# Cross attentions of a decoder: a second, transposed set of scores with the maxima added on TensorE

**Profiler page.** How to read it: one execution, slowest core, us unless ns; L and a number is a source line. 1 busy time by engine, 2 the same in 40 slices (tenths; PEclk the granted TensorE clock), 3 DMA queues, 4 the chain that set the end, 5 groups by cost and what they waited for, 6 DMA issues and landing times.

```text
span 317.4 us, 5033 instructions; the slowest of 8 cores (310.7 to 317.4 us)
## 1 busy us (share of the span) xinstructions
PE 259.9 (82%) x1893; PEld 200.2 (63%) x1893; DVE 189.8 (60%) x542; ACT 130.7 (41%) x270; POOL 74.3 (23%) x76
## 2 busy tenths in 40 slices
PE   0789889886897898998758869976997995999793
PEld 0656673664884887555647553665885785799572
DVE  1458648756359924794556468737647949924233
ACT  2453554663334540162654413636365354500320
POOL 3000069100562401000100062010004629901000
PEclk9999999999699799999979999999988886565887
DMA  7999400000000001100000000100000000000000
GB/s 160 341 307 306 137 1 0 2 0 2 0 0 2 0 2 23 81 0 2 0 0 2 2 1 0 68 2 0 1 0 0 2 0 3 0 0 1 2 0 17
DMA packets 3728, 11.64 MB, mean 37 GB/s; under 512 B 756, under 2 KB 1780, under 8 KB 3320
## 3 DMA queue, kind: packets, MB, share of 16 engines
q1 hardware_dynamic: 3272, 10.96, 11.2%
q10 hardware_dynamic: 432, 0.37, 0.4%
HBM read 11.19 MB, written 0.13 MB: 36 GB/s over the span
## 4 chain that ended last, share of the span: by engine, by line
PE 49%; DVE 15%; ACT 13%; issue 11%; DMA 4%; POOL 3%; DVEq 3%; SPq 1%; POOLq 0%; ACTq 0%
PE PSA L593 8%; PE PSA L672 7%; DMA W<-in_w 4%; PE PSA L717 3%; PE PSA L1132 3%; PE PSA L869 2%; PE PSA L728 2%; DVE PH L1539 2%; DVE MX L1537 2%; ACT KM L1210 2%; ACT L1199 2%; POOL RSTD L470 2%; PE PSA L914 2%; PE PSA L737 2%; PE PSA L1078 1%
## 5 line engine op out<-in xcount | busy, mean ns | idle before, releaser
L593 PE MATMUL PSA<-ONES 128*128 128x128 f32 x430 | 64.8, 309 | 3.8 <-DVE HIST L1967 3.6
L593 PEld LDWEIGHTS PSA<-ONES 128*128 128x128 f32 x430 | 61.8, 225 | 5.4 <-issue 4.5
L470 POOL TENSOR_TENSOR RSTD<-VEPS,HALF 128x2 f32<-128x2 f32 x14 | 9.8, 699 | 176.4 <-DVE VEPS L1491 176.4
L672 PE MATMUL PSA<-KM,QN 128*128 128x512 f32 x64 | 30.9, 607 | 3.3 <-DVE PH L1539 1.0
L1220 ACT ACTIVATE PH<-PH 128x1024 f32<-128x1024 f32 x16 | 17.0, 1060 | 21.5 <-DVE PH L1530 15.2
L1203 ACT ACTIVATE XNT<-PSA 128x256 f32<-128x256 f32 x9 | 3.5, 384 | 54.2 <-PE PSA L604 54.2
L672 PEld LDWEIGHTS PSA<-KM,QN 128*128 128x128 f32 x64 | 11.2, 189 | 17.0 <-issue 9.1
L1537 DVE TENSOR_REDUCE MX<-PSA 128x8 f32<-128x1024 f32 x16 | 19.4, 1212 | 1.1 <-PE PSA L681 0.8
L1539 DVE TENSOR_TENSOR PH<-PSA,MX 128x1024 f32<-128x1024 f32 x16 | 19.6, 1224 | 0.6
L1199 ACT ACT_TABLE_LOAD x14 | 18.0, 1283 | 2.4 <-issue 2.2
L717 PE MATMUL PSA<-K,PH 128*128 128x128 f32 x128 | 16.4, 276 | 1.0 <-ACT PH L1220 1.0
(11 more groups left out here) (351 smaller groups left out, 527.0 us busy)
## 6 DMA issues: line engine op xcount, KB each, us to landing
W<-in_w SPq DMA_DIRECT2D x1, 2048.0 KB, 19.4
W<-in_w SPq DMA_DIRECT2D x1, 1412.0 KB, 24.0
ROWS<-in_rows SPq DMA_DIRECT2D x1, 1232.0 KB, 13.5
W<-in_w SPq DMA_DIRECT2D x2, 512.0 KB, 22.5
W<-in_w SPq DMA_DIRECT2D x1, 768.0 KB, 11.6
W<-in_w SPq DMA_DIRECT2D x3, 256.0 KB, 20.8
V<-in_conv SPq DMA_DIRECT2D x1, 768.0 KB
W<-in_w SPq DMA_DIRECT2D x1, 640.0 KB, 8.0
```

Of the source, the lines that this page charges most:

```text
L470: pool.tensor_tensor(dst, src, HALF[:], ALU.pow).then_inc(root_ready.sem, 1)
L593: pe.matmul(bank[:, 0:P], ONES[:], ONES[:], start=True, stop=True)
L672: return pe.matmul(banks[n], QN[:, n, tok(i)], KM[:, i, 4 * h:4 * h + 4].rearrange("p r t -> p (r t)"), start=p != "L1x", stop=p != "L0a", ...
```

**Old kernel.**

| | us |
|---|---|
| time, median of 2 runs | 315.65 (314.71 to 316.59) |
| the profiled execution, its time | 319.2 |
| the profiled execution, span of its slowest core (core 1) | 317.4 |
| spans of its eight cores | 310.7 to 317.4 |
| TensorE busy (matmul) | 259.9 (82% of the span) |
| VectorE busy | 189.8 (60%) |
| ScalarE busy | 130.7 (41%) |
| GpSimd busy | 74.3 (23%) |

**Task.**

```python
def _L1_xattn_ref(query, key, value, mask, Wq, bq, Wk, bk, Wv, bv, Wo, bo):
    q = _split_heads(query @ Wq.T + bq)      # [b, 16, 128, 8]
    k = _split_heads(key @ Wk.T + bk)
    v = _split_heads(value @ Wv.T + bv)
    scores = jnp.einsum('bhqd,bhkd->bhqk', q, k) / jnp.sqrt(jnp.float32(HEAD_DIM))
    scores = jnp.where(mask, jnp.float32(-1000000000.0), scores)
    attn = jax.nn.softmax(scores, axis=-1)
    out = jnp.einsum('bhqk,bhkd->bhqd', attn, v)
    out = out.transpose(0, 2, 1, 3).reshape(out.shape[0], -1, EMBED)
    return out @ Wo.T + bo
...
x = x + _L1_xattn_ref(_layernorm(x, axis=-1), ctx_1024, ctx_1024, mask_Bx1xSxS2_bk1, L1_xattn_Wq, ...)
```

**Patch.** Scores of a sequence are now made twice. First with queries on the partitions, all 16 heads at once in four banks, by four matmuls that each use 32 rows of the array (four heads); VectorE only takes their negated maxima. TensorE transposes the maxima, ScalarE (sequence 0) or VectorE (sequence 1) copies them to SBUF. Then TensorE makes the scores again with keys on the partitions, in the same banks, and adds the negated maxima with one matmul of 128 columns per head over 32 rows. ScalarE takes exp straight from PSUM. The result has the layout that the product with the values needs, so the eight transposes per unit and their copies go. The mask of `L1x` is added to both sets of scores. The keys made ahead need one copy of all rows and four masked ones, where there were eight masked ones; the queries are written in one operation, and ScalarE makes four masked copies of them.

```diff
-    [(f"{p}.{n}", 1) for p in CROSS for n in ("bq", "bk")] + [(f"{p}.bklane", LANES) for p in CROSS] + [("lane", LANES), ("residue", 4), ("lane16", 4)]
+    [(f"{p}.{n}", 1) for p in CROSS for n in ("bq", "bk")] + [(f"{p}.bklane", 4) for p in CROSS] + [("lane", LANES), ("residue", 4), ("pick", 4), ("lane16", 4)]
...
+        KLANES, QLANES = KM[:, :, 0:4, :], KM[:, :, 4:8, :]
+        QALL, KALL = QN[:, 0, :], QN[:, 1, :]
+        EXP_ORDER = (1, 0, 3, 2)
+        MXN, MXT, PICK = POS[:, 16:18, :], POS[:, 18:20, :], POS[:, 20:24, :]
...
+            pool.wait_ge(cols_loaded, 16)
+            pool.wait_ge(s_psum.sem, s_psum.at("L0a", UNITS))
+            pool.memset(MXN, 0.0)
+            for r in range(4):
+                ins = pool.tensor_scalar(PICK[:, r, :], ONES[:], col("pick", r), None, ALU.mult)
+            ins.then_inc(pick_ready, 1)
...
-                pe.wait_ge(shifted.sem, shifted.at(behind, UNITS - 1))
+                read = (shifted, UNITS - 1) if behind == "L0a" else (exp_ready, 0)
+                pe.wait_ge(read[0].sem, read[0].at(behind, read[1]))
...
+            def cross_attention(p):
+
+                def scores_for_max(i):
+                    if p == "L1x":
+                        pe.wait_ge(negi_ready, 1)
+                        for s in range(4):
+                            if i == 0 and s == 3:
+                                pe.wait_ge(q_ready.sem, q_ready.at(p))
+                            pe.matmul(units(PS[4 * i + s]), NEGI[:], mid(MKB[:, i, :], 4), start=True, stop=False, skip_group_check=True)
+                    pe.wait_ge(q_ready.sem, q_ready.at(p))
+                    pe.wait_ge(ahead_last.sem, ahead_last.at(p))
+                    for s in range(4):
+                        mm = pe.matmul(units(PS[4 * i + s]), QALL[strip_of(s), tok(i)], KLANES[strip_of(s), i], start=p != "L1x", stop=True,
+                                       skip_group_check=True)
+                    mm.then_inc(s_psum.sem, 1)
+
+                def transposed_scores(i):
+
+                    def dots(s):
+                        if p == "L1x":
+                            pe.matmul(units(PS[4 * i + s]), MKB[:, i, :], mid(NEGI[:], 4), start=True, stop=False, skip_group_check=True)
+                        pe.matmul(units(PS[4 * i + s]), KALL[strip_of(s), tok(i)], QLANES[strip_of(s), i], start=p != "L1x", stop=False,
+                                  skip_group_check=True)
+
+                    def add_maxima(h):
+                        for r in range(4):
+                            for s in (2 * h + 1, 2 * h):
+                                mm = pe.matmul(PS[4 * i + s][:, tok(r)], PICK[strip_of(s), r, :], MXT[strip_of(s), i, :], start=False, stop=True,
+                                               skip_group_check=True)
+                        mm.then_inc(t_psum.sem, 1)
+
+                    pe.wait_ge(q_lanes.sem, q_lanes.at(p))
+                    pe.wait_ge(max_taken.sem, max_taken.at(p, 2 * i))
+                    dots(1)
+                    pe.wait_ge(max_taken.sem, max_taken.at(p, 2 * i + 1))
+                    pe.transpose(PS[4 * i][:, 0:P], MXN[:, i, :], ident).then_inc(max_psum.sem, 1)
+                    for s in (2, 3):
+                        dots(s)
+                    spread = (max_spread, max_spread_dve)[i]
+                    pe.wait_ge(spread.sem, spread.at(p))
+                    add_maxima(1)
+                    dots(0)
+                    add_maxima(0)
+
+                def weighted_values(k, bank):
+
+                    i, h = EXP_ORDER[k] // 2, EXP_ORDER[k] % 2
+                    pe.wait_ge(exp_ready.sem, exp_ready.at(p, max(k, 1)))
+                    for j in range(8):
+                        mm = pe.matmul(bank[STRIP * (j % 4):STRIP * (j % 4) + HD + 1, tok(2 * h + j // 4)], VE[:, i, 8 * h + j, :],
+                                       PH[:, EXP_ORDER[k], tok(j)], start=True, stop=True)
+                    return mm
+
+                def values_back(i, bank):
+                    for c in range(4):
+                        mm = pe.transpose(bank[:, tok(c)], OVS[:, i, tok(c)], ident)
+                    mm.then_inc(ov_psum.sem, 1)
+
+                scores_for_max(0)
+                keep_clock(8, PS[7])
+                scores_for_max(1)
+                transposed_scores(0)
+                transposed_scores(1)
+                pe.wait_ge(ahead_values.sem, ahead_values.at(p))
+                weighted_values(0, PS[0])
+                weighted_values(1, PS[0]).then_inc(pv_psum.sem, 1)
+                weighted_values(2, PS[7]).then_inc(pv_psum.sem, 1)
+                pe.wait_ge(ov_ready.sem, ov_ready.at(p, 0))
+                values_back(0, PS[1])
+                weighted_values(3, PS[5]).then_inc(pv_psum.sem, 1)
+                keep_clock(3, PS[4])
+                pe.wait_ge(ov_ready.sem, ov_ready.at(p, 1))
+                pe.wait_ge(ov_last.sem, ov_last.at(p))
+                values_back(1, PS[6])
+                if p != "L2x":
+                    keys_ahead({"L0x": "L1x", "L1x": "L2x"}[p], p)
                 if p != "L0x":
                     for i in range(B):
-                        outputs(p, i)
-                    pe.wait_ge(shifted.sem, shifted.at(p, 3))
+                        outputs(p, i, 7 * i)
                     project(p, PS[3])
-                if p == "L1x":
-                    keys_ahead(following, p)
 
...
-                attention(p)
+                cross_attention(p)
...
-                for r in range(4 * late, 4 * late + 4):
-                    ins = act.activation(KM[:, :, r, :], split(PS[2][:, 0:T]), func, scale=col("lane", r), bias=col(f"{p}.bklane", r))
-                ins.then_inc((ahead_last if late else ahead_first).sem, 1)
+                if late:
+                    act.activation(KALL, PS[2][:, 0:T], func, bias=col(f"{p}.bk")).then_inc(ahead_last.sem, 1)
+                    return
+                for r in range(4):
+                    ins = act.activation(KLANES[:, :, r, :], split(PS[2][:, 0:T]), func, scale=col("residue", r), bias=col(f"{p}.bklane", r))
+                ins.then_inc(ahead_first.sem, 1)
...
+            def cross_attention(p):
+                act.wait_ge(q_ready.sem, q_ready.at(p))
+                for r in range(4):
+                    ins = act.activation(QLANES[:, :, r, :], split(QALL), ACT.Copy, scale=col("residue", r))
+                ins.then_inc(q_lanes.sem, 1)
+                act.wait_ge(max_psum.sem, max_psum.at(p, 0))
+                act.activation(MXT[:, 0, :], PS[0][:, 0:P], ACT.Copy).then_inc(max_spread.sem, 1)
+                for k, m in enumerate(EXP_ORDER):
+                    act.wait_ge(t_psum.sem, t_psum.at(p, k))
+                    act.activation(PH[:, m, :], PSA[:, 2 * m:2 * m + 2, :].rearrange("p n u -> p (n u)"), ACT.Exp,
+                                   scale=float(HD) ** -0.5).then_inc(exp_ready.sem, 1)
+                act.wait_ge(pv_psum.sem, pv_psum.at(p, 2))
+                act.activation(OVS[:, 1, 0:T], PS[5][:, 0:T], ACT.Copy).then_inc(ov_last.sem, 1)
                 if p != "L0x":
-                    for i in range(B):
-                        act.wait_ge(ot_psum.sem, ot_psum.at(p, i))
-                        act.activation(OT[:, tok(i)], PS[i][:, 0:P], ACT.Copy).then_inc(ot_ready.sem, 1)
+                    outputs(p, 7)
 
...
-                    for n in range(2):
-                        half = half_of(n)
-                        act.activation(QN[half, n, :], PT_[3][half], func, bias=col(f"{p}.bq", rows_of=half)).then_inc(q_ready.sem, 1)
+                    act.activation(QALL, PT_[3], func, bias=col(f"{p}.bq")).then_inc(q_ready.sem, 1)
                 if p == "L0x":
                     act.wait_ge(some_psum, 1)
                     act.activation(SOME[:], PT_[6], ACT.Copy).then_inc(some_ready, 1)
-                    keys_ahead(p, 1)
-                attention(p)
+                cross_attention(p)
                 if p == "L0x":
...
             keys_ahead("L0x", 0)
             values_ahead("L0x")
+            keys_ahead("L0x", 1)
             cross("L0x")
...
+            def cross_attention(p):
+                dve.wait_ge(pick_ready, 1)
+                for m in range(UNITS):
+                    i, h = m // 2, m % 2
+                    dve.wait_ge(s_psum.sem, s_psum.at(p, i))
+                    dve.tensor_reduce(MXN[:, i, half_of(h)].rearrange("p (n x) -> p n x", n=2)[:, :, 0:4],
+                                      PSA[:, 2 * m:2 * m + 2, :].rearrange("p n (r t) -> p n r t", t=P), AX_X, ALU.max, negate=True).then_inc(max_taken.sem, 1)
+                dve.wait_ge(max_psum.sem, max_psum.at(p, 1))
+                dve.tensor_copy(MXT[:, 1, :], PS[4][:, 0:P]).then_inc(max_spread_dve.sem, 1)
+                dve.wait_ge(pv_psum.sem, pv_psum.at(p, 0))
+                dve.tensor_copy(OVS[:, 0, :], PS[0]).then_inc(ov_ready.sem, 1)
+                dve.wait_ge(pv_psum.sem, pv_psum.at(p, 1))
```

(123 more changed lines are left out.)

**Outcome.** The edit cost 5.6% of the run time.

The changed kernel takes 333.73 us (median of all 11 runs), the kernel before 316.68 us (median of all 10). Over the runs that are compared it takes 1.0555 times as long, 95% interval 1.0502 to 1.0608. Its profiled execution has a span of 331.7 us on the slowest core (core 5).

What follows compares the result with a forecast made beforehand. VectorE was taken to bind the cross attentions before, TensorE after. Gains of 0.3 us (L2x), 1.0 (L0x) and about 1.2 (feed-forward) against about 4 lost in L1x made 1.5 us slower; forecast 316.6 us, range 311 to 322.

Steps and rivals of the forecast that it cites:

- VectorE binds the cross attentions before, and TensorE becomes their limit: Cross attentions: VectorE's maximum and subtraction, 1.21 us each per 1,024 columns, bind first; without subtractions and transposes, TensorE's doubled scores limit.
- The masked attention loses about 4 us: L1x: masks at 0.21 us, 12 more on the path, part strips 2 and 3 (0.86 us twice); about 4 us lost.
- The clock stays as it is: Whole kernel: the prediction names no change of TensorE's clock and gives no size for one.
- The unmasked attention of layer 2 gives 0.3 us: L2x, first scores to second transposes back: 15.7 us against 16.0 before, a gain of 0.3 us.
- the part behind: L2x, after the second scores: products, copies and the filler before the last transposes back, about 3.2 us.
- The attention of layer 0 gives 1.0 us: L0x: gains 1.0 us, as its scores also start 0.6 us earlier.
- The shorter chain of key copies gives 1.2 us to the feed-forward behind it: Behind L0x: three of four late ScalarE key copies (1.95 us) go; about 1.2 us come back before TensorE's transposes limit.
- It ends clearly slower if single and paired strips overlap worse than the four-strip rows show, at 325 us: Strip steps: worse overlap costs 0.9 us more in each of ten to twelve places, 325 us; slower by over 2% had 0.12.

**Why the prediction was wrong: the masked attention lost TensorE's clock.**

The prediction was no change (316.6 us, 311 to 322); the kernel got 5.55% slower (316.68 us before, 333.73 us after, medians of all runs). Its own sum, 1.5 us slower than the 315.65 us known then, makes 317.2 us and not 316.6; that changes nothing below.

The main cause is one stage, the masked cross attention of layer 1: 24.5 us before, 41.9 to 43.8 us after on the eight cores. On core 5 (43.5 us) about 11 of these 19 us are TensorE's clock, which falls from 2.4 to 1.2 GHz for 23.8 us while TensorE is busy all the time. It falls because the mask matmuls, which need all rows, stand between the second scores, which use a strip of 32 rows each, so that one strip works alone in, or at the start of, each of the four score steps of a sequence. With the same matmuls in an order in which three strips overlap the clock stays at 1.00, the stage takes 28.2 us, and the kernel takes 1.0032 of before (0.9988 to 1.0076): the loss of the kernel is gone. Without any mask the stage takes 25.3 us, also at 1.00. With 24 more unread matmuls over all rows the stage takes 38.8 us, also at full clock, though it does 6.0 us more work; so the turns of mask and strips alone don't cost the clock, but only together with how little full-array work stands between them. With the mask's steps put into the unmasked attention of layer 2 that one took 45.0 instead of 34.0 us, but on cores at a clock of 0.81, where it fell to 0.50 even without them (13.5 us, 23.5 us with them). So the mask's steps are what costs the clock where it is at 1.00, and at 0.81 less is enough.

The Trainium skill, page "TensorE: Matmul & The Clock Gate", section "HAM oscillation — how this bites in real kernels", puts a fall to half clock down to gaps between bursts of matmuls. The traces here show a fall without such gaps, and they decide: 23.8 us at half clock with 23.8 us busy.

Point by point:

- *VectorE binds the cross attentions before, and TensorE becomes their limit.* Right. VectorE's maxima take 1.2 us for two banks and no longer bind; the exp waits 27.0 us in all for the matmuls that add the maxima.
- *The masked attention loses about 4 us.* The mechanism was named (masks on the path, strips 2 and 3 parted), the size was missed: at full clock the changed order costs an estimated 32.8 us, 8.3 us over the 24.5 before. The second scores with their maxima take 7.4 us a sequence with the mask and 4.4 us without, 3.0 us more, where 1.7 us were counted (four masks of 0.21 us, and 0.86 us for strips 2 and 3). In the run with the added matmuls a mask takes 0.31 us up to the scores behind it (132.95 to 133.26), not 0.21, and a single strip 1.05 us up to the next full-array matmul (131.13 to 132.18), not 0.86. That is 2.6 of the 4.3 us that were missed; 0.8 us more are in the parts that every cross attention shares, as told for layer 2; the rest wasn't taken apart.
- *The clock stays as it is.* This was the step that failed. It was never written down: the sum took every duration from rows at a clock of 1.00. It was worth about 11 us on core 5 (43.5 us, against 32.8 us at full clock), more than all terms that were counted.
- *The unmasked attention of layer 2 gives 0.3 us.* It loses 0.3 us where the clock stays at 1.00 (26.1 us on cores 3, 6 and 7; 25.7 us before). On core 6 the second scores took 8.7 us (208.98 to 217.70 us), as counted (8.8), but the first scores took 4.0 instead of 3.7 us and the part behind 3.8 instead of 3.2 us, 16.5 us in all instead of 15.7. The 1.2 us lost on core 2 hold about 3 us at a clock of 0.50 at the start of the stage; the kernel before shows the same fall on core 6 (26.7 us), so it isn't the change's alone.
- *The attention of layer 0 gives 1.0 us.* It gave 0.2 us: its scores start 0.4 us earlier (0.6 was counted), but from there to the second transposes back it takes 16.5 us, 0.3 us more than before.
- *The shorter chain of key copies gives 1.2 us to the feed-forward behind it.* Right: its input now comes 3.59 us after the norm's inverse root, where it came after 4.78 us, and on core 2, at a clock of 1.00 in both, the stage is 1.2 us shorter.
- *It ends clearly slower if single and paired strips overlap worse than the four-strip rows show, at 325 us.* The side was right, the reason wrong: the strips overlap nearly as counted, 1.13 us for two and for three of them. The Trainium skill, page "TensorE: Matmul & The Clock Gate", section "Why this matters for your kernels", says that matmuls on separate 32-row groups run at the same time and that one alone takes as long as one over all rows; the traces agree, with 1.13 us for three and 1.02 us for one, and 3.67 us for four in a row over all rows before.

The rest behind the attention of layer 2 is 4.2 us shorter on core 2 (101.17 to 97.00 us), with the same number of matmuls (447) there. Its middle third ran at a clock of 0.88 instead of 0.74. On the other cores it takes 96.4 to 98.5 us, 100.9 to 106.6 us before. Why isn't shown; it stays open, as does how thinly the array may be used before its clock falls.

**What to carry to other kernels.**

Small matmuls on strips of rows are only cheap while several strips run together: a full-array matmul between them parts them, and a long run of single strips can halve TensorE's clock though it never idles (43.5 against 28.2 us for the same matmuls, about 11 us of it the clock and 4.6 us the lost overlap). Put the full-array matmuls first and the strips behind one another, and look at the granted clock of the stage before adding up durations taken at 1.00. The margin can be thin: of ten cores at a clock of 0.81, nine fell to 0.50 for 6.5 to 20 us even in the unmasked attention of layer 2.

**What the runs showed of the hardware.**

TensorE's clock can fall to half while its matmul records leave no gap: 0.51 over 23.8 us with 23.8 us busy. Work added in the form of matmuls over all 128 rows kept it at 1.00 and made the stage 5 us shorter (43.8 to 38.8 us). A full-array bf16 matmul of 512 columns takes 0.31 us up to the 32-row fp32 one behind it (132.95 to 133.26 us), 0.22 us each where full-array matmuls stand before and behind (two from 131.02 to 131.45 us, core 2 of before); a single 32-row fp32 matmul of 512 columns takes 1.05 us up to the next full-array one (131.13 to 132.18 us), against 0.87 us each over all rows (two from 129.28 to 131.02 us).
